# A vision transformer block on eight cores: inputs laid out as blocks, a new order around the softmax, and the first experts divided otherwise

## The chip, the cores and the metric

The kernel runs on one Trainium2 chip with all 8 of its cores. Each core takes 4 of the 32 images and does the whole computation for them; the cores exchange nothing. The metric is the time of the slowest core in microseconds (us).

A core has TensorE (PE, multiplications; PEld is its weight load), VectorE (DVE), ScalarE (ACT), GpSimd (POOL) and SyncE (SP), each with its own instructions in order, and 16 DMA engines. Here they meet only in semaphores that the kernel sets and waits for by hand.

## The reference

Each image of 3 × 128 × 128 is cut into 64 patches of 768 numbers.

```python
h = patches @ W_proj.T + b_proj                     # (32, 64, 192)
h = concat([cls_tok, h], axis=1)                    # (32, 65, 192)
h = h + attention(layernorm(h))                     # 12 heads of 64, causal
h = h + ffn(layernorm(h))
# attention: scores = q @ k.T / 8, position a sees positions <= a; softmax; @ v; @ W_O + b_O
# ffn: shared expert + 8 routed experts (silu(x @ w1.T) * (x @ w3.T)) @ w2.T, inner size 128;
#      routing: sigmoid scores, 4 groups of 2, the best 2 groups, then the best 2 experts,
#      weights divided by their sum
```

## The kernel before

A core's 4 × 64 = 256 patch rows are two tiles of 128 (`t` = 0, 1), two images each. The class rows are the same in all images until the output, since position 0 sees only itself, so they are computed once beside the tiles; TC = 257 columns are the two tiles and that one row. All is in f32 but for the fillers and the causal mask.

**Start.** SP issues every large load in one queue (L212 to L229): six chunks of `first` (projection weights and tile 0's pixels side by side, one chunk for each 128 of the 768 inputs), `pixels1` in two halves with `crows` (class token) between them, then `wv`, `wqk`, `small`, `wv_t`, `wo`, `bout`, `wffn`, `w2`. ACT issues `bproj`. PE first runs fillers (`keep_warm`, L288, 128 x 512 multiplications whose result nobody reads), then `embed` (L292) chunk by chunk as each lands, with fillers between, `projection_bias` (L296, a row of ones by `bproj`), and the second tile. DVE takes the statistics (`deviation`), POOL the power −1/2 (`inverse_deviation`, L249), ACT copies `h0`, DVE normalises to `xn`, PE turns it (`turn`, L305, L306), and ACT copies it to `x1` and, with the class token's column subtracted (`cneg`), to `xv`. From `xv` come values and keys, from `x1` queries.

**Attention.** Four units `u` of 128 query rows by six heads: 0 and 1 are tiles 0 and 1 with the first six heads, 2 and 3 the same with the last six. For each: scores on PE (L327, L337), `shift` on DVE (L742, L744: maximum, subtraction), `exp` on ACT, `sums` and `probabilities` on DVE (L750, L753, L758), `turn_p` on PE (L367), `keep_p` on ACT (L640), `values` on PE (L378), `keep_z` on ACT (L646) and DVE (L793), and `project` on PE (L387). `values_first` (L346) and `values_rest` (L352) make v of a tile. `class_values`, `class_rows` and `class_output` carry the class token through the attention; DVE's part of `class_output` (L780 to L787) also adds it to `h0`, which `residual` needs.

**Experts.** `residual` adds, DVE and POOL normalise, `repeat_h1` (ACT, L611) doubles the last 64 columns, which `normalise` reads, PE turns tile 0, and `hidden_first` and `hidden_rest` (L394, L399) of experts 0 to 2 run on tile 0's columns while tile 1 is still being normalised; then follow tile 1's turn, the gate (`gate_first` L415, `gate_rest` L420, in three groups of columns: tile 0, tile 1, class row), and the rest of the columns of the three experts. `silu_of` (ACT, L657) and `product` (DVE, L843) make `hid`, `down(e)` (L431) multiplies by `w2`, and `gather` (DVE, L851, L854) adds up. The routing is 16 small DVE steps, `product` of the first three experts between them. From expert 3 on PE alternates two experts' `hidden` with two `down`.

Every engine's order is written out by hand as a list of calls. PE's around the change:

```python
            pe.wait_ge(q_kept, HH + 1)
            pe.wait_ge(p_done, 1)
            turn_p(0)
            values_first(1)
            pe.wait_ge(q_kept, HP)
            pe.wait_ge(k_kept, 4)
            pe.wait_ge(s_shifted, 2)
            scores(2, 3)
```

Of the kernel before, what the change touches and what calls it, by code (L numbers as in the profile page):

```python
# [9 lines left out]
ACT = mybir.ActivationFunctionType  # L10
AX_X = mybir.AxisListType.X

P = 128
# [7 lines left out]
def vit_tower(nc, w_and_x0, x_1, w_qk, w_v, w_v_turned, w_o, w_ffn, w_2, smalls, b_out_rows, b_proj, cls_rows, out):  # L21
# [6 lines left out]
    D = out.shape[1]  # L28
    KC = w_and_x0.shape[1]
# [3 lines left out]
    HD = HP * P  # L33
# [15 lines left out]
    with ExitStack() as ctx:  # L49
        def sb(name, shape, dt=F32):  # L50
            return ctx.enter_context(nc.sbuf_tensor(name, shape, dt))

        def sem(name):
            return ctx.enter_context(nc.semaphore(name))
# [7 lines left out]
        ones = sb("ones", [1, P])  # L62
# [20 lines left out]
        bproj = sb("bproj", [1, D])  # L83
# [47 lines left out]

        d_first = [sem(f"d_first{c}") for c in range(KC)]
        d_x1 = [sem(f"d_x1_{c}") for c in range(2)]
# [3 lines left out]
        d_cls, d_bproj, d_wvt, d_small, d_bout, d_wo, d_w2, stored = (sem(n) for n in (  # L137
            "d_cls", "d_bproj", "d_wvt", "d_small", "d_bout", "d_wo", "d_w2", "stored"))
        consts, ones_set, ident_set, pick_set = (sem(n) for n in ("consts", "ones_set", "ident_set", "pick_set"))
# [28 lines left out]
        def token_bank(t):  # L168
            return bank[t]
# [39 lines left out]
        @block.sync  # L209
        def _(sp):  # L210
            for c in range(KC):
                sp.dma_start(first[:, c, :], w_and_x0[:, c, :]).then_inc(d_first[c], 16)  # L212
            sp.dma_start(pixels1[:, 0:3, :], x_1[:, 0:3, :]).then_inc(d_x1[0], 16)
            sp.dma_start(crows[:], cls_rows).then_inc(d_cls, 16)
            sp.dma_start(pixels1[:, 3:6, :], x_1[:, 3:6, :]).then_inc(d_x1[1], 16)
            sp.dma_start(wv[:, 0:HD], w_v[:, 0:HD]).then_inc(d_wv[0], 16)
            sp.dma_start(wv[:, HD:], w_v[:, HD:]).then_inc(d_wv[1], 16)
            for half in range(2):
                sp.dma_start(wqk[:, half, 0:QKA], w_qk[:, half, 0:QKA]).then_inc(d_qk[2 * half], 16)
                sp.dma_start(wqk[:, half, QKA:], w_qk[:, half, QKA:]).then_inc(d_qk[2 * half + 1], 16)  # L220
                if half == 0:
                    sp.dma_start(small[:], smalls).then_inc(d_small, 16)
                    sp.dma_start(wv_t[:], w_v_turned).then_inc(d_wvt, 16)
            sp.dma_start(wo[:], w_o).then_inc(d_wo, 16)
            sp.dma_start(bout[:], b_out_rows).then_inc(d_bout, 16)
            for i in range(3):
                e = slice(3 * i, 3 * i + 3)
                sp.dma_start(wffn[:, e, :], w_ffn[:, e, :]).then_inc(d_ffn[i], 16)
            sp.dma_start(w2[:], w_2).then_inc(d_w2, 16)  # L229

            sp.wait_ge(c_stored, 1)
            sp.dma_start(out[0:IMG, :], c_out[:]).then_inc(stored, 16)
            for t in range(NT):
                sp.wait_ge(y_kept, NT * (NE - 1) + t + 1)
                sp.dma_start(out[IMG + t * P:IMG + (t + 1) * P, :], acc[:, t, :]).then_inc(stored, 16)
            sp.wait_ge(stored, 48)

        @block.gpsimd
        def _(pool):
            steps = [0]  # L240
# [24 lines left out]
            step(nc.gpsimd.memset(pick[:], 0.0))  # L265
            for g in range(4):
                step(nc.gpsimd.memset(pick[32 * g:32 * g + 1, :], 1.0))
            pool.sem_inc(pick_set, 1)
# [16 lines left out]
        def _(pe):  # L285
            def keep_warm(n, dst):
                for _ in range(n):
                    pe.matmul(dst[:], warm, nc.const_aps.tensor(1.0, [P, 512], BF16), start=True, stop=True)  # L288

            def embed(t, c):  # L290
                pixels = (pixels0, pixels1)[t]
                return pe.matmul(token_bank(t)[:, 0:D], pixels[:, c, :], wproj[:, c, :],  # L292
                                 start=(c == 0 and t == 0), stop=(c == KC - 1))

            def projection_bias(t):
                pe.matmul(token_bank(t)[:, 0:D], ones[:], bproj[:], start=(t == 1), stop=False)  # L296

            def class_column(dst):
                for part in range(2):
                    mm = pe.matmul(dst[:, part:part + 1], c_xn2[:, part * P:(part + 1) * P], ones[:, 0:1],  # L300
                                   start=True, stop=True)
                mm.then_inc(c_col2, 1)
# [298 lines left out]
        def _(act):  # L601
# [73 lines left out]
            keep_p(0)  # L675
            keep_q(4)
            keep_q(5)
            exp(2)
# [21 lines left out]
            nc.scalar.activation(unused[:], ones[0:1, 0:1], ACT.Silu)  # L700
# [6 lines left out]
        def _(dve):  # L707
# [154 lines left out]

            dve.wait_ge(consts, 1)
# [5 lines left out]
            dve.wait_ge(tok_done, 1)  # L869
            deviation(0, token_bank(0)[:, 0:D], mv1, stats1, ln1)  # L870
            dve.wait_ge(d_cls, 16)
            class_deviation(c_row, c_mv, c_stats, c_step)
            dve.wait_ge(h0_full, 1)
            normalise(0, h0[:, 0, :], mv1, ln1, xn1)
# [5 lines left out]

            dve.wait_ge(tok_done, 2)
# [138 lines left out]
```

## Time and profile before

| | us |
|---|---|
| median of 3 runs | 73.91 (73.13 to 75.77) |
| profiled execution | 74.64 |
| its slowest core's span (core 3) | 72.9 |
| spans of the other cores | 70.8 to 71.1 |
| busy, core 3: PE, DVE, ACT, POOL | 65.0, 39.4, 18.8, 7.8 |
| DMA: bytes, mean rate | 7.48 MB, 103 GB/s |

The span of a core runs from its first to its last instruction; the time of the execution is somewhat longer. PE's busy time contains the fillers. Loads are all done by 28 us.

### The profile page before, as it was taken

The numbers are of one execution on the slowest core, as the hardware profiler recorded it, in microseconds if no ns is written. First come the engines' busy times: TensorE is split into PE (matmuls) and PEld (weight loads), VectorE is DVE, ScalarE is ACT, GpSimd is POOL, SyncE is SP. The second block draws the span as 40 slices with busy tenths as digits, with TensorE's granted clock in tenths as the row PEclk, the third lists the DMA queues.
The fourth block names the chain that finished last, engine by engine and source line by source line (L and its number), as shares of the span: only waits on it lengthen the run. The fifth ranks groups of instructions, "written<-read, shape, count | busy, mean of one in ns | idle before, by whom it ended". The sixth has DMA issues, their size and how long they took to land.

```text
span 72.9 us, 1430 instructions; the slowest of 8 cores (70.8 to 72.9 us)
## 1 busy us (share of the span) xinstructions
PE 65.0 (89%) x544; PEld 46.6 (64%) x544; DVE 39.4 (54%) x125; ACT 18.8 (26%) x50; POOL 7.8 (11%) x29
## 2 busy tenths in 40 slices
PE   5999699989999996998858699999989999999950
PEld 2354368655767855655648468889777877957430
DVE  0400038433949799499591775204199862907860
ACT  3300011244024074349350320137320404021100
POOL 5200006084006000000000323000000000000000
PEclk9999999999999999999999999995599999999999
DMA  0878899999999971000000000000000000000003
GB/s 3 232 143 177 241 284 330 312 258 308 342 318 319 337 294 65 4 9 0 0 0 9 0 0 0 0 0 0 0 0 0 0 9 0 0 0 4 0 2 108
DMA packets 3616, 7.48 MB, mean 103 GB/s; under 512 B 533, under 2 KB 2458, under 8 KB 3610
## 3 DMA queue, kind: packets, MB, share of 16 engines
q1 hardware_dynamic: 3608, 7.40, 34.2%
q8 instruction: 4, 0.07, 0.4%
q14 instruction: 2, 0.02, 0.1%
q10 hardware_dynamic: 2, 0.00, 0.0%
HBM read 7.20 MB, written 0.20 MB: 102 GB/s over the span
## 4 chain that ended last, share of the span: by engine, by line
PE 68%; DVE 14%; DMA 8%; issue 3%; SPq 2%; ACT 2%
PE bank L394 13%; PE bank L431 10%; DMA first<-w_and_x 8%; PE bank L399 7%; PE bank L387 6%; PE bank L311 6%; PE bank L292 4%; PE bank L346 4%; DVE s L744 3%; DVE smax L742 3%; PE bank L288 3%; PE bank L317 2%; PE bank L337 2%; DVE z L793 2%; SPq L212 2%
## 5 line engine op out<-in xcount | busy, mean ns | idle before, releaser
L288 PE MATMUL bank<-const-bfloat16-1.0 128*128 128x512 bf16 x26 | 9.4, 470 | 0.8 <-PEq L1009 0.8
L394 PE MATMUL bank<-x,wffn 128*128 128x257 f32 (+2 forms) x48 | 9.9, 361 | 0.1
L394 PEld LDWEIGHTS bank<-x,wffn 128*128 128x128 f32 x48 | 8.2, 217 | 1.1 <-issue 0.6
L431 PE MATMUL bank<-w,hid 128*128 128x192 f32 x36 | 7.5, 343 | 0.2 <-DVE hid L843 0.2
L431 PEld LDWEIGHTS bank<-w,hid 128*128 128x128 f32 x36 | 5.7, 189 | 2.1 <-issue 1.3
L843 DVE TENSOR_TENSOR hid<-bank,silu 128x257 f32<-128x257 f32 x9 | 3.8, 420 | 5.9 <-ACT silu L657 5.9
L854 DVE SCALAR_TENSOR_TENSOR acc<-bank,cw,acc 128x192 f32<-128x192 f32 x16 | 5.9, 411 | 1.6 <-PE bank L431 1.6
L657 ACT ACTIVATE silu<-bank 128x257 f32<-128x257 f32 x9 | 3.4, 385 | 11.9 <-PE bank L399 11.7
L387 PE MATMUL bank<-wo,z 128*128 128x192 f32 x24 | 4.6, 335 | 1.7 <-DVE z L793 1.7
L399 PE MATMUL bank<-x,wffn 64*128 64x257 f32 (+2 forms) x48 | 5.8, 376 | 0.0
L249 POOL TENSOR_TENSOR mv<-mv,power 128x1 f32<-128x1 f32 x4 | 2.2, 558 | 29.2 <-DVE mv L720 29.2
L288 PEld LDWEIGHTS bank<-const-bfloat16-1.0 128*128 128x128 bf16 x26 | 2.8, 115 | 3.9 <-issue 3.7
L387 PEld LDWEIGHTS bank<-wo,z 128*128 128x128 f32 x24 | 3.8, 189 | 2.3 <-ACT z L646 1.8
L399 PEld LDWEIGHTS bank<-x,wffn 64*128 64x128 f32 x48 | 4.1, 218 | 1.4 <-issue 1.2
L716 DVE BATCH_NORM_STATS2 stats<-bank 128x6 f32<-128x192 f32 x2 | 0.7, 366 | 7.7 <-PE bank L292 7.7
L311 PE MATMUL bank<-x,wqk 128*128 128x256 f32 x12 | 3.8, 396 | 0.0
L292 PE MATMUL bank<-first 128*128 128x192 f32 x12 | 3.1, 343 | 0.6 <-DMA first<-w_and_x 0.6
L311 PE MATMUL bank<-xv,wqk 128*128 128x256 f32 x12 | 3.7, 388 | 0.0
L636 ACT ACTIVATE s<-s 128x390 f32<-128x390 f32 x4 | 2.1, 528 | 5.7 <-DVE s L744 5.7
L604 ACT COPY h<-bank 128x192 f32<-128x192 f32 x2 | 0.6, 319 | 11.2 <-DVE stats L716 11.2
L626 ACT ACTIVATE q<-bank,small 128x256 f32<-128x256 f32 x6 | 2.5, 472 | 3.8 <-PE bank L317 3.8
L292 PEld LDWEIGHTS bank<-first 128*128 128x128 f32 x12 | 2.1, 190 | 1.9 <-DMA first<-w_and_x 1.5
(122 smaller groups left out, 101.4 us busy)
## 6 DMA issues: line engine op xcount, KB each, us to landing
wffn<-w_ffn SPq DMA_DIRECT2D x3, 576.0 KB, 13.6
first<-w_and_x SPq DMA_DIRECT2D x6, 160.0 KB, 5.3
w<-w SPq DMA_DIRECT2D x1, 864.0 KB, 15.8
wqk<-w_qk SPq DMA_DIRECT2D x2, 384.0 KB, 9.1
wv_t<-w_v_turned SPq DMA_DIRECT2D x1, 576.0 KB, 9.2
wo<-w_o SPq DMA_DIRECT2D x1, 576.0 KB, 11.5
pixels<-x SPq DMA_DIRECT2D x2, 192.0 KB, 7.0
wv<-w_v SPq DMA_DIRECT2D x1, 384.0 KB, 7.7
```

The source lines that it names most:

```text
L288: pe.matmul(dst[:], warm, nc.const_aps.tensor(1.0, [P, 512], BF16), start=True, stop=True)
L292: return pe.matmul(token_bank(t)[:, 0:D], pixels[:, c, :], wproj[:, c, :], start=(c == 0 and t == 0), stop=(c == KC - 1))
L311: pe.matmul(pair_place(jj, kind), w, (x1, xv)[kind][:, 0, :], start=(PAIR_SIDE[jj] == 0 or jj == HH), stop=False, skip_group_check=True)
L346: pe.matmul(value_bank(t, half)[:, 0:HD // 2], xv[:, 0, ts], wv[:, half * (HD // 2):(half + 1) * (HD // 2)], start=True, stop=False)
L387: mm = pe.matmul(project_bank(t)[:, 0:D], z[:, j, t, :], wo[:, j, :], start=(j == 0), stop=(j == HP - 1))
L394: pe.matmul(hidden_bank(e, n)[:, cols], wffn[:, e, n * P:(n + 1) * P], x2[:, 0, cols], start=True, stop=False, skip_group_check=True)
L399: mm = pe.matmul(hidden_bank(e, n)[:, cols], wffn[rows, e, 2 * P:3 * P], x2[rows, 1, cols], start=False, stop=True, skip_group_check=True)
L431: mm = pe.matmul(y_place(e, t), hid[:, e, t * P:(t + 1) * P], w2[:, e, :], start=True, stop=True)
L626: nc.scalar.activation(q[:, jj, :], pair_place(jj, 0), ACT.Identity, bias=bq[:, jj:jj + 1]).then_inc(q_kept, 1)
L657: nc.scalar.activation(silu[:, e % 3, :], hidden_bank(e, 0)[:, 0:TC], ACT.Silu).then_inc(silu_done, 1)
L843: nc.vector.tensor_tensor(hid[:, e, :], hidden_bank(e, 1)[:, 0:TC], silu[:, e % 3, :], ALU.mult).then_inc(f_prod, 1)
L854: ins = nc.vector.scalar_tensor_tensor(out=acc[:, t, :], in0=y, scalar=cw[:, t, e:e + 1], in1=acc[:, t, :], op0=ALU.mult, op1=ALU.add)
```

## The change

- `w_and_x0`, `w_qk`, `w_v`, `w_ffn` are laid out in memory so that each transfer reads one unbroken block: the rests of `w_qk` and `w_v` become arrays of their own, `first` comes as three blocks of two chunks, `pixels1` in one transfer.
- `crows` is issued by ACT, ahead of `bproj`. The bias is no longer ones (1 row) by `bproj` (1 row) but `pick` (128 rows, ones in rows 0, 32, 64, 96) by a `bproj` tile of 128 rows that DVE clears and whose row 0 is loaded. `pick` is set first on POOL.
- PE's start: both biases after the first pair of chunks; fillers are fewer (26 in all before, 18 after); `turn(0)` directly behind the second tile.
- DVE does the class token's statistics before tile 0's; ACT copies `xv` of tile 0 before `h0` of tile 1.
- Around the softmax: `values_first(1)` before `turn_p(0)`; ACT's `keep_p(0)` after the last two q; `class_output` on PE after `turn_p(2)`; `values(3)` before `project(1)`; on DVE `keep_z(1)` and `keep_z(2)` after `probabilities(3)`, then `class_output`.
- Experts: 0 and 1 are divided by tiles, 2 runs whole behind them; the gate of tile 0 runs with the first half; ACT's `repeat_h1(1)` comes before the class column.

```diff
-            for c in range(KC):
-                sp.dma_start(first[:, c, :], w_and_x0[:, c, :]).then_inc(d_first[c], 16)
-            sp.dma_start(pixels1[:, 0:3, :], x_1[:, 0:3, :]).then_inc(d_x1[0], 16)
-            sp.dma_start(crows[:], cls_rows).then_inc(d_cls, 16)
-            sp.dma_start(pixels1[:, 3:6, :], x_1[:, 3:6, :]).then_inc(d_x1[1], 16)
-            sp.dma_start(wv[:, 0:HD], w_v[:, 0:HD]).then_inc(d_wv[0], 16)
-            sp.dma_start(wv[:, HD:], w_v[:, HD:]).then_inc(d_wv[1], 16)
+            for c in range(KC // 2):
+                sp.dma_start(first[:, 2 * c:2 * c + 2, :], w_and_x0[c]).then_inc(d_first[c], 16)
+            sp.dma_start(pixels1[:], x_1).then_inc(d_x1, 16)
+            sp.dma_start(wv[:, 0:HD], w_v).then_inc(d_wv[0], 16)
+            sp.dma_start(wv[:, HD:], w_v_rest).then_inc(d_wv[1], 16)
...
@@ gpsimd
-            nc.gpsimd.memset(ones[:], 1.0).then_inc(ones_set, 1)
+            step(nc.gpsimd.memset(pick[:], 0.0))
+            for g in range(4):
+                step(nc.gpsimd.memset(pick[32 * g:32 * g + 1, :], 1.0))
+            pool.sem_inc(pick_set, 1)
...
+            inverse_deviation(c_mv[:, 1:2], c_step, 3)
             inverse_deviation(mv1[:, 0, 1:2], ln1[0], 3)
-            inverse_deviation(c_mv[:, 1:2], c_step, 3)
...
@@ tensor
-                pe.matmul(token_bank(t)[:, 0:D], ones[:], bproj[:], start=(t == 1), stop=False)
+                pe.matmul(token_bank(t)[:, 0:D], pick[:], bproj[:], start=(t == 1), stop=False)
...
-            for c in range(KC):
+            for c in range(KC // 2):
                 pe.wait_ge(d_first[c], 16)
-                mm = embed(0, c)
-                if c == 3:
-                    pe.wait_ge(ones_set, 1)
+                embed(0, 2 * c)
+                mm = embed(0, 2 * c + 1)
+                if c == 0:
+                    pe.wait_ge(pick_set, 1)
                     pe.wait_ge(d_bproj, 16)
-                    projection_bias(0)
-                if c < 5:
-                    keep_warm((2, 1, 1, 1, 1)[c], bank[3])
-            mm.then_inc(tok_done, 1)
-            projection_bias(1)
-            keep_warm(2, bank[3])
-            for c in range(2):
-                pe.wait_ge(d_x1[c], 16)
-                for i in range(3):
-                    mm = embed(1, 3 * c + i)
-                if c == 0:
+                    for t in range(NT):
+                        projection_bias(t)
+                elif c == 1:
                     keep_warm(2, bank[3])
             mm.then_inc(tok_done, 1)
             keep_warm(1, bank[3])
+            pe.wait_ge(d_x1, 16)
+            for c in range(KC):
+                mm = embed(1, c)
+            mm.then_inc(tok_done, 1)
...
+            values_first(1)
             pe.wait_ge(q_kept, HH + 1)
             pe.wait_ge(p_done, 1)
             turn_p(0)
-            values_first(1)
...
             values(1)
-            pe.wait_ge(c_rows_kept, 1)
-            pe.wait_ge(pick_set, 1)
-            class_output()
             pe.wait_ge(p_done, 3)
             turn_p(2)
+            pe.wait_ge(c_rows_kept, 1)
+            class_output()
             pe.wait_ge(p_kept, 3)
             values(2)
...
             project(2)
+            pe.wait_ge(p_kept, 4)
+            values(3)
             pe.wait_ge(s_shifted, 4)
             project(1)
-            pe.wait_ge(p_kept, 4)
-            values(3)
...
-            for e in range(3):
+            for e in range(2):
                 hidden_first(e, early)
+            pe.wait_ge(h1_done, 2)
+            gate_first(0)
             pe.wait_ge(c_out_kept, 3)
             pe.wait_ge(c_step2, 5)
             class_column(class_bank)
-            for e in range(3):
+            for e in range(2):
                 hidden_rest(e, early, False)
+            gate_rest(0)
...
-            gate_first(0)
             gate_first(2)
             pe.wait_ge(x2_kept, 2)
             gate_first(1)
-            for g in range(NG):
-                mm = gate_rest(g)
-            mm.then_inc(gate_done, 1)
-            for e in range(3):
+            gate_rest(1)
+            gate_rest(2).then_inc(gate_done, 1)
+            for e in range(2):
                 hidden_first(e, late)
-            for e in range(3):
+            for e in range(2):
                 hidden_rest(e, late, True)
+            hidden_first(2, slice(0, TC))
+            hidden_rest(2, slice(0, TC), True)
             down(0)
@@ scalar
-            act.dma_start(bproj[:], b_proj).then_inc(d_bproj, 16)
+            act.dma_start(crows[:], cls_rows).then_inc(d_cls, 16)
+            act.wait_ge(bproj_clear, 1)
+            act.dma_start(bproj[0:1, :], b_proj).then_inc(d_bproj, 16)
...
-            keep_h0(1)
             act.wait_ge(cneg_kept, 1)
             keep_xv(0)
+            keep_h0(1)
...
-            keep_p(0)
             keep_q(4)
             keep_q(5)
+            keep_p(0)
...
             keep_x2(0)
+            repeat_h1(1)
             act.wait_ge(c_col2, 1)
...
-            repeat_h1(1)
...
@@ vector
+            nc.vector.memset(bproj[:], 0.0).then_inc(bproj_clear, 1)
...
-            keep_z(1)
             sums(3)
             probabilities(3)
+            keep_z(1)
+            keep_z(2)
             class_output()
-            keep_z(2)
             residual(0)
```

On DVE, `class_deviation` of `crows`, `c_col` and `cneg` also move, from around `normalise(0, ...)` to ahead of the wait for `tok_done` 1.

## Rows read from the trace of the kernel before

**Rows 1.** Spans and mean granted clock of the cores
```profile
core 0: 71.1 us, clock 1.000
...
core 3: 72.9 us, clock 0.977
```

**Rows 2.** Chain of waits, core 0, start: start us, us, what
```profile
12.28 0.99 PE bank L292 x6
...
14.42 1.53 PE bank L346 x4
```

**Rows 3.** Timeline, core 3, start: start us, busy us, instructions, idle time before
```profile
0.74 2.74 SPq L212 DMA_DIRECT2D first<-w_and_x  x6
...
0.78 4.50 PE L288 MATMUL bank<-const-bfloat16-1.0 128*128 128x512 bf16 x11 [0.78 <-PEq L1009]
...
8.48 0.59 PE L296 MATMUL bank<-bproj,ones 1*128 1x192 f32 x2
...
14.14 0.32 ACT L604 COPY h<-bank 128x192 f32<-128x192 f32 x1 [3.01 <-DVE stats L716]
```

**Rows 4.** DMA issues, core 0: count, KB each, median us to landing
```profile
pixels<-x SPq DMA_DIRECT2D x2, 192.0 KB, 6.7
...
wv<-w_v SPq DMA_DIRECT2D x1, 384.0 KB, 8.6
```

**Rows 5.** Windows, core 3: busy by engine, granted clock, DMA share, GB/s
```profile
2.50:3.00 0.50, 0.50 (x3) 0.22 (x2) 0.28 (x2) 0.02 (x1) 0.12 (x1) 1.00 0.99 297
...
4.00:4.50 0.50, 0.50 (x2) 0.15 (x1) 0.00 (x0) 0.00 (x0) 0.00 (x0) 1.00 0.62 85
```

**Rows 6.** Timeline, core 3, ahead of the second scores
```profile
27.93 0.52 PE L367 MATMUL bank<-ident,pn 128*128 128x128 f32 x3 [0.71 <-DVE pn L758]
...
28.28 1.46 PE L346 MATMUL bank<-wv,xv 128*128 128x384 f32 x4
...
28.86 0.85 ACT L626 ACTIVATE q<-bank,small 128x256 f32<-128x256 f32 x2
...
30.86 0.56 DVE L742 TENSOR_REDUCE smax<-bank 128x6 f32<-128x390 f32 x1 [0.86 <-PE bank L337]
```

**Rows 7.** Chain of waits, core 3, the projections
```profile
38.53 2.19 PE bank L387 x12
40.72 0.58 PE bank L378 x24
...
41.83 1.21 PE bank L387 x6
```

**Rows 8.** Chain of waits, core 0, last projection to the first `down` and behind it
```profile
42.60 0.11 PE bank L305
...
43.38 1.57 PE bank L394 x12
...
45.48 0.87 PE bank L399 x12
...
48.44 1.53 PE bank L394 x12
...
51.33 0.92 PE bank L431 x4
52.24 1.73 PE bank L394 x8
53.98 1.07 PE bank L399 x8
```

**Rows 9.** Chain of waits, core 3, the gate and the experts' second half
```profile
48.11 0.76 PE bank L420 x6
48.88 2.58 PE bank L394 x12
```

**Rows 10.** Timeline, core 3, second tile's normalised rows and ACT's table load
```profile
46.30 0.41 DVE L724 TENSOR_SCALAR xn<-h,mv 128x256 f32<-128x256 f32 x1 [1.49 <-ACT h L611]
...
49.12 1.28 ACT L700 ACT_TABLE_LOAD   x1
```

More of the change, by code:

```diff
@@ L18, with vit_tower @@
 SUM_EPS = 1e-06
-def vit_tower(nc, w_and_x0, x_1, w_qk, w_v, w_v_turned, w_o, w_ffn, w_2, smalls, b_out_rows, b_proj, cls_rows, out):
+def vit_tower(nc, w_and_x0, x_1, w_qk, w_qk_rest, w_v, w_v_rest, w_v_turned, w_o, w_ffn, w_2, smalls, b_out_rows, b_proj, cls_rows, out):
     D = out.shape[1]
-    KC = w_and_x0.shape[1]
+    KC = x_1.shape[1]
     DR = D - P
@@ L61, in vit_tower @@
         causal_b = sb("causal_b", [P, SU], BF16)
-        ones = sb("ones", [1, P])
         warm = nc.const_aps.tensor(1.0, [P, P], BF16)
@@ L82, in vit_tower @@
         c_row, c_column = crows[:, 0:D], crows[:, D:D + 2]
-        bproj = sb("bproj", [1, D])
+        bproj = sb("bproj", [P, D])
         bout = sb("bout", [P, D])
@@ L130, in vit_tower @@
         y_part = sb("y_part", [P, D])
-        d_first = [sem(f"d_first{c}") for c in range(KC)]
-        d_x1 = [sem(f"d_x1_{c}") for c in range(2)]
+        d_first = [sem(f"d_first{c}") for c in range(KC // 2)]
         d_qk = [sem(f"d_qk{n}") for n in range(4)]
@@ L136, in vit_tower @@
         d_ffn = [sem(f"d_ffn{i}") for i in range(3)]
-        d_cls, d_bproj, d_wvt, d_small, d_bout, d_wo, d_w2, stored = (sem(n) for n in (
-            "d_cls", "d_bproj", "d_wvt", "d_small", "d_bout", "d_wo", "d_w2", "stored"))
-        consts, ones_set, ident_set, pick_set = (sem(n) for n in ("consts", "ones_set", "ident_set", "pick_set"))
+        d_x1, d_cls, d_bproj, d_wvt, d_small, d_bout, d_wo, d_w2, stored = (sem(n) for n in (
+            "d_x1", "d_cls", "d_bproj", "d_wvt", "d_small", "d_bout", "d_wo", "d_w2", "stored"))
+        consts, bproj_clear, ident_set, pick_set = (sem(n) for n in ("consts", "bproj_clear", "ident_set", "pick_set"))
         pool_step = sem("pool_step")
@@ L210, in _ @@
         def _(sp):
-            for c in range(KC):
-                sp.dma_start(first[:, c, :], w_and_x0[:, c, :]).then_inc(d_first[c], 16)
-            sp.dma_start(pixels1[:, 0:3, :], x_1[:, 0:3, :]).then_inc(d_x1[0], 16)
-            sp.dma_start(crows[:], cls_rows).then_inc(d_cls, 16)
-            sp.dma_start(pixels1[:, 3:6, :], x_1[:, 3:6, :]).then_inc(d_x1[1], 16)
-            sp.dma_start(wv[:, 0:HD], w_v[:, 0:HD]).then_inc(d_wv[0], 16)
-            sp.dma_start(wv[:, HD:], w_v[:, HD:]).then_inc(d_wv[1], 16)
+            for c in range(KC // 2):
[3 more added lines that the diff above has]
+            sp.dma_start(wv[:, HD:], w_v_rest).then_inc(d_wv[1], 16)
             for half in range(2):
-                sp.dma_start(wqk[:, half, 0:QKA], w_qk[:, half, 0:QKA]).then_inc(d_qk[2 * half], 16)
-                sp.dma_start(wqk[:, half, QKA:], w_qk[:, half, QKA:]).then_inc(d_qk[2 * half + 1], 16)
+                sp.dma_start(wqk[:, half, 0:QKA], w_qk[half]).then_inc(d_qk[2 * half], 16)
+                sp.dma_start(wqk[:, half, QKA:], w_qk_rest[half]).then_inc(d_qk[2 * half + 1], 16)
                 if half == 0:
@@ L226, in _ @@
             for i in range(3):
-                e = slice(3 * i, 3 * i + 3)
-                sp.dma_start(wffn[:, e, :], w_ffn[:, e, :]).then_inc(d_ffn[i], 16)
+                sp.dma_start(wffn[:, 3 * i:3 * i + 3, :], w_ffn[i]).then_inc(d_ffn[i], 16)
             sp.dma_start(w2[:], w_2).then_inc(d_w2, 16)
@@ L261, in _ @@
             pool.sem_inc(consts, 1)
+            inverse_deviation(c_mv[:, 1:2], c_step, 3)
             inverse_deviation(mv1[:, 0, 1:2], ln1[0], 3)
-            inverse_deviation(c_mv[:, 1:2], c_step, 3)
             inverse_deviation(mv1[:, 1, 1:2], ln1[1], 3)
[L265 to L268, printed above, removed]
             nc.gpsimd.memset(g_best[:, :, NR:NR + 1], SUM_EPS)
@@ L295, in projection_bias @@
             def projection_bias(t):
-                pe.matmul(token_bank(t)[:, 0:D], ones[:], bproj[:], start=(t == 1), stop=False)
+                pe.matmul(token_bank(t)[:, 0:D], pick[:], bproj[:], start=(t == 1), stop=False)
             def class_column(dst):
                 for part in range(2):
-                    mm = pe.matmul(dst[:, part:part + 1], c_xn2[:, part * P:(part + 1) * P], ones[:, 0:1],
+                    mm = pe.matmul(dst[:, part:part + 1], c_xn2[:, part * P:(part + 1) * P], pick[0:1, 0:1],
                                    start=True, stop=True)
@@ L699, in _ @@
                                  ).then_inc(gate_exp, 1)
-            nc.scalar.activation(unused[:], ones[0:1, 0:1], ACT.Silu)
+            nc.scalar.activation(unused[:], c_mv[0:1, 0:1], ACT.Silu)
             for e in range(NE):
@@ L868, in _ @@
                                   causal[:].unsqueeze(1).to_broadcast([P, 2 * HH, NK])).then_inc(consts, 1)
-            dve.wait_ge(tok_done, 1)
-            deviation(0, token_bank(0)[:, 0:D], mv1, stats1, ln1)
             dve.wait_ge(d_cls, 16)
             class_deviation(c_row, c_mv, c_stats, c_step)
-            dve.wait_ge(h0_full, 1)
-            normalise(0, h0[:, 0, :], mv1, ln1, xn1)
             dve.wait_ge(c_step, 4)
@@ L879, in _ @@
             nc.vector.tensor_scalar(cneg[:], c_col[:], -1.0, None, ALU.mult).then_inc(cneg_kept, 1)
+            dve.wait_ge(tok_done, 1)
+            deviation(0, token_bank(0)[:, 0:D], mv1, stats1, ln1)
+            dve.wait_ge(h0_full, 1)
+            normalise(0, h0[:, 0, :], mv1, ln1, xn1)
             dve.wait_ge(tok_done, 2)
@@ L977, with blocks @@
     w_proj = np.broadcast_to(chunks(np.asarray(L0_tok_W_proj).T), (cores, 128, len(L0_tok_W_proj.T) // 128, D))
-    w_and_x0 = np.ascontiguousarray(np.concatenate([w_proj, xt[..., :128]], 3))
+    def blocks(a, n):
+        return np.ascontiguousarray(a.reshape(a.shape[0], 128, n, -1, a.shape[-1]).transpose(0, 2, 1, 3, 4))
+    w_and_x0 = blocks(np.concatenate([w_proj, xt[..., :128]], 3), 3)
     x_1 = np.ascontiguousarray(xt[..., 128:])
@@ L993 @@
         "x_1": x_1[0],
-        "w_qk": np.concatenate([qk_first, qk_rest], 2),
-        "w_v": np.concatenate([w_v[:128], v_rest], 1),
+        "w_qk": qk_first.transpose(1, 0, 2),
+        "w_qk_rest": qk_rest.transpose(1, 0, 2),
+        "w_v": w_v[:128],
+        "w_v_rest": v_rest,
         "w_v_turned": w_v.reshape(D, hp, 128).transpose(2, 1, 0),
         "w_o": chunks(np.asarray(L0_attn_W_O).reshape(nh * dh, D)),
-        "w_ffn": np.concatenate([w1[:128], w3[:128], np.concatenate([w1[128:], w3[128:]], 0)], 2),
+        "w_ffn": blocks(np.concatenate([w1[:128], w3[:128], np.concatenate([w1[128:], w3[128:]], 0)], 2)[None], 3)[0],
         "w_2": np.concatenate([np.asarray(L0_ffn_sw2)[None], np.asarray(L0_ffn_w2)]).transpose(2, 0, 1),
```

## The prediction, made before the changed kernel was run

> **What bounds the kernel now.** I read the spans of the cores first [rows 1]. The profiled execution took 74.64 us, 1.74 us more than the span of its slowest core, core 3, with 72.9 us and a mean clock of 0.977. Core 0, with 71.1 us, ran at full clock throughout; had every core done so, the time would be about 71.1 + 1.74 = 72.8 us. The median of the three runs, 73.91, lies 0.73 us under the profiled one and between the two. My sums are differences between stretches; I take them from 73.9.
>
> Next the chain of waits. It begins with pieces of `first` landing; then PE (TensorE) embeds both tiles, on core 0 until 12.28 + 0.99 = 13.27 us, and the values begin at 14.42 [rows 2]. A good part of PE's time until then is filler. Around the softmax the chain goes back and forth between VectorE (DVE) and PE [rows 6, 7]. From the last projection on it is PE nearly alone [rows 8]. So three things are to be asked: when data lands, what DVE and PE wait for around the softmax, and how much PE has to do before the first `down`.
>
> **Part 1, the start.** Six transfers of 160 KB (rows of 1,280 bytes) become three of 320 KB (rows of 2,560), `pixels1` becomes one, and `crows` goes from eighth place in SP's queue to ACT's. Six issues take SP 2.74 us, so 0.46 each [rows 3]. `pixels1`, last half issued at about 0.74 + 8 × 0.46 = 4.4, is now out at 2.1, `wv` at 2.6 instead of 4.9.
>
> *If transfers are no limit*, PE's own work decides. The 11 fillers end at 5.28 [rows 3]. Then: first pair of chunks 0.65 (a tile of six takes twice 0.97 to 0.99 [rows 2], so 0.33 a chunk), both biases 1.1 (0.59 at most each [rows 3]), second pair 0.65, two fillers 0.43, third pair 0.65, one filler 0.2, second tile 1.95: end of embedding at 10.9 us.
>
> *If the blocks gain nothing*, the last half of `pixels1` lands some 6.7 us after its issue as now, at 11.2 or a little later [rows 4]: the bytes ahead of it are the same. One semaphore now covers both halves, so all 1.95 us come behind it: 13.2 to 13.6 us, a loss of up to 0.3.
>
> Which end? The windows show 297 GB/s at 2.5 us and 85 GB/s at 4.0 us, the engines busy 0.62 of the time, with the same small rows and with all six issues out before 3.5 us [rows 5]. So something other than orders was missing; larger blocks with half as many descriptors can mend that, but the 297 shows that the row's size alone is no limit. I take a point halfway: embedding ends at 12.1, a gain of 1.2 us (bounds −0.3 and 2.4).
>
> The Trainium skill (DMA: Bandwidth & Descriptors, "Why small descriptors are slow (HBM only)") has a descriptor pay about 3 cycles on top of one per 32 bytes. That is 43 cycles for 40 at 1,280 bytes, so halving the count would give less than 4%, an estimate from that page, and by it this part is nearly nothing. The row at 2.5 us agrees with it; the one at 4.0 us does not.
>
> Behind the embedding one filler goes (0.2 us), and ACT no longer copies tile 1's `h0` (14.14 us, after an idle time for DVE's statistics [rows 3]) ahead of `xv`: another 0.2. That copy then ends about when it did. So the values begin 1.6 us sooner, at 12.8 (bounds 0 and 2.8). `wv` must keep up: on core 0 it took 8.6 us to land, to 13.5 [rows 4]; it is now issued 2.3 us sooner. I count no stall, with no margin to speak of. The stretch behind is PE back to back.
>
> Costed at nothing: `pick` is set first on POOL (five steps, some 1.2 us more ahead of the constants, which are wanted at 13 us). DVE now stands for `crows` ahead of tile 0's statistics. Landed by 6 us, its own work of some 2 us ends before PE has tile 0 at 8.7; landed at 7, tile 0's statistics come a few tenths late, still under the second tile's embedding, behind which `turn(0)` is queued. PE stands for `bproj` after the first pair; it is one row, issued at about 1.3 us, after DVE has cleared the tile.
>
> **Part 2, the second scores.** Before, PE stands 0.71 us until `pn` is ready, then `turn_p(0)` (0.52) and `values_first(1)`, which ends at 28.28 + 1.46 = 29.74; the scores follow at once. ACT copies `pt` between q(3) and the last two q, which end at 28.86 + 0.85 = 29.71 [rows 6]. After: `values_first(1)` begins about 0.8 us sooner in PE's gap and ends at 28.45, `turn_p(0)` at 29.0; ACT has the last q at 28.3. The scores come at 29.0, **0.75 us sooner**. DVE stands 0.86 us before it takes them [rows 6], so it follows in full. The moved `keep_p(0)` ends near 29.6, ahead of `values(0)` behind the scores.
>
> **Part 3, softmax to projection.** DVE's `sums(3)` and `probabilities(3)` no longer wait behind `keep_z(1)`, and `class_output` stands behind `keep_z(2)`, which today ends just ahead of project(2) at 38.53 [rows 7]. With 0.75 us off, pn(2) ends at 33.9 and pn(3) at 35.2 (three DVE operations, 1.3 us). PE: project(0) until 34.0, values(1) 34.5, `turn_p(2)` 35.0, class output 35.6; values(2) also waits for ACT's copy of `pt` (0.5 us) and ends at 36.15. `keep_z(2)` ends at 36.5, project(2) starts at 36.7: **1.8 us sooner in all**, 1.05 of it from here. DVE's class output (four operations of about 0.3 us) lies under project(2) (half of 2.19).
>
> `values(3)` now precedes `project(1)`. Today project(3) stands 0.53 us behind it (40.72 + 0.58 to 41.83 [rows 7]). After, DVE reaches `keep_z(3)` behind residual and deviation at 39.2 and ends at 39.5, project(1) ends at 39.6: **0.35 us** gained. Parts 2 and 3 give 2.2 us (bounds 1.2, if the new order ahead of values(2) costs a microsecond, and 2.4).
>
> **Part 4, the first experts.** On core 0 project(3) ends at 42.60 = E and `down(0)` starts at 51.33 = E + 8.73 [rows 8]. Now ACT stands for the class column ahead of `repeat_h1(1)`, and DVE stands 1.49 us for that [rows 10]; moved ahead, the copy is no limit, and PE's queue decides. From E + 0.78: first half of two experts 1.57 × 8/12 = 1.05, tile 0's gate 0.25, class column 0.53 (45.48 − 43.38 − 1.57), rest 0.87 × 8/12 = 0.58, gate rest 0.25 (a third of 0.76 [rows 9]). So turn(1) at E + 3.44, now E + 3.8 (right behind the rest, 45.48 + 0.87 = 46.4). From there to the late half takes 2.0 us (to 48.44); a gate rest less gives 1.77, the other gate work lying under ACT's copy of `x2`: E + 5.2. Late half of two experts 1.53 × 8/12 + 0.58 = 1.6, third expert whole (1.73 + 1.07) / 2 = 1.4: `down(0)` at E + 8.2. Now PE stands from 50.84 to 51.33 for silu and product; the third expert covers that. silu(0) follows ACT's table load (1.28 us [rows 10]) and product(0) ends near E + 7.85, ahead of `down(0)` by 0.35. Gain 0.5, and 0.15 more since the first `down` runs closed up: **0.65 us** (bounds 0.2 and 0.8).
>
> **Sum.** 1.6 + 2.2 + 0.65 = 4.45 us: 73.9 − 4.45 = 69.4, and 0.1 off for a dip of the clock that may go: 69.3.
>
> **Rivals.**
> - *The blocks gain nothing*: start gain 0, so 70.9 us. For it the 297 GB/s with small rows, against it the 85. The skill's rule above leads here.
> - *A new wait takes part 3's gain*: `turn_p(2)` and class output stand before values(2). If `keep_z(2)` comes at 37.6, 1.1 us are lost: 70.4, with the first rival 72.0.
> - *Slower: the clock at its low level.* On core 3 twelve multiplications took 2.58 us against core 0's 1.53 [rows 8, 9]. Eight fillers are removed at the start; if PE stands for data and the clock falls from 2.4 to 1.2 GHz in the dense stretch behind, each us of work costs about 0.7 more. It takes over 8 us of such work to lose 6 and pass 75.4. Against it: core 0 kept full clock through all its waits [rows 1], and the later stretches get denser.
>
> **Numbers.** Forecast 0.64 (its own range 67.6 to 70.3), blocks nothing 0.18, new wait 0.12, trouble that leaves it within 2% 0.03, slower 0.03. Eight in ten: from 67.3 (start near its floor, all clocks full) to 71.4 (no start gain and half of part 3 lost). About 2% is what a measurement of this kernel can tell from no change, so faster is under 72.4: faster 0.92, same 0.05, slower 0.03.
>
> **What would show it.** Values beginning at 12.8 (14.4: blocks nothing; under 12: more than thought). No PE gap of 0.7 us ahead of `turn_p(0)`. project(2)'s start to project(3)'s end in 4.15 us instead of 4.5. `xn(1)` no longer released by `repeat_h1`. project(3)'s end to `down(0)` in 8.2 us. Wrong would be: `wv` landing after it is wanted, DVE standing for `crows` when tile 0 is done, PE standing for silu at `down(0)`, or a clock under 1 in several cores.

## The result, and the profile after

| | before | changed |
|---|---|---|
| median of 5 runs | 74.24 us | 71.56 us |
| ratio | | 0.9575, 95% interval 0.9454 to 0.9696 |
| span of a core at full clock, median over all executions | 70.7 to 70.9 | 66.9 |
| core executions with a mean clock under 0.98 | 46 of 336 | 19 of 56 |

The change makes the kernel faster by 4.3% by the ratio, some 3.1 us. A core that keeps its clock gains more, 3.8 us; the rest is given back, because the time is that of the slowest of eight cores. The ratio is taken between executions that were not slowed on one die, while the last two rows count every execution of which each core's clock and span are known (for the kernel before the ones beside the experiments below), without one of 82.03 us here and one of 79.36 us of `three_divided` below, in which the cores of a whole die ran at mean clocks of 0.81 to 0.92.

Spans and clocks of the cores of the changed kernel's profiled execution (70.35 us); they answer to [rows 1]:

```profile
core 0: 66.5 us, clock 1.000
core 1: 68.5 us, clock 1.000
...
core 4: 68.3 us, clock 0.969
...
core 6: 68.1 us, clock 0.973
```

Three cores are late, for two reasons: core 1's pixels land late, cores 4 and 6 lose their clock.

The chain of waits on core 0 of the changed kernel, start us, us, what, cut to the pieces that are read below:

```profile
2.12 7.22 DMA pixels<-x
9.34 0.04 issue
9.39 2.22 PE bank L286 x12
...
12.44 1.53 PE bank L340 x4
...
24.78 1.49 PE bank L340 x4
26.27 0.33 PE bank L361 x3
26.60 0.29 PE bank L321 x4
...
34.22 1.21 PE bank L381 x6
35.43 0.51 PE bank L372 x24
35.94 2.38 PE bank L381 x12
38.32 0.11 PE bank L299
...
39.09 1.13 PE bank L388 x8
40.22 0.12 PE bank L409 x2
40.34 0.53 PE bank L294 x4
40.87 0.65 PE bank L393 x8
41.52 0.12 PE bank L414 x2
...
43.39 1.09 PE bank L388 x8
44.48 0.65 PE bank L393 x8
45.13 1.06 PE bank L388 x4
46.19 0.63 PE bank L393 x4
46.83 0.85 PE bank L425 x4
```

The values begin at 12.44 us, not 14.42 [rows 2]. In the kernel before, core 0 waited last for a chunk of `first`, and PE had 4.6 us of its own work behind it until 13.27 us:

```profile
2.59 6.04 DMA first<-w_and_x
...
9.81 0.52 PE bank L296 x2
10.33 0.54 PE bank L288 x2
10.87 0.97 PE bank L292 x6
11.84 0.43 PE bank L288 x2
```

In the changed kernel it waits last for `pixels1`, which lands at 9.34 us, and has 2.22 us behind it. Fillers and bias (1.7 us of the 4.6, with one filler of 0.22 at 9.27) no longer stand there. So the start gains by what PE has behind the last landing as well as by the landings. `values_first(1)` (L340), `turn_p(0)` (L361) and the second scores (L321) follow each other without a gap, where PE had stood 0.71 us [rows 6]. project(2), values(3), project(1), project(3) take 4.10 us from 34.22 to 38.32, where it was 4.51 from 38.53 to 43.04 [rows 7]. From project(3)'s end to `down(0)` it is 46.83 − 38.32 = 8.51 us, was 8.73 [rows 8].

Over the eight cores of the two profiled executions, in medians: values begin at 12.8 us, were 14.4 (−1.6); values to tile 0's second turn 25.9 us, were 28.2 (−2.3); from there to `down(0)` 8.51 us, were 8.73 (−0.2); from there to the end 19.67, were 19.74 (−0.1). The last three lengths hardly differ between the cores that keep their clock. The first does: it varies by 2.1 us over the cores of the changed kernel, and its median lies between 13.9 and 14.4 us in the profiles of the five kernels with the old start, between 12.8 and 13.2 in the four that have the changed start whole. So the start is worth 1.6 us in this pair of profiles and somewhat less elsewhere, and a difference of 0.4 us between full-clock spans can come from when the data lands.

Now what is given back. The changed kernel's core 4 in the same stretch, as windows (busy by engine, granted clock, DMA share, GB/s) and as chain:

```profile
43.00:44.00 1.00, 1.00 (x8) 0.96 (x8) 0.04 (x1) 0.25 (x2) 0.00 (x0) 0.84 0.00 0
44.00:45.00 1.00, 1.00 (x6) 1.00 (x6) 0.80 (x4) 1.00 (x1) 0.00 (x0) 0.50 0.00 0
...
47.00:48.00 1.00, 1.00 (x6) 0.61 (x6) 0.93 (x5) 0.27 (x1) 0.00 (x0) 0.95 0.00 0
```

```profile
43.70 1.99 PE bank L388 x8
45.69 1.16 PE bank L393 x8
46.85 1.20 PE bank L388 x4
```

At 43.7 us the clock falls from 2.4 to 1.2 GHz, and the eight multiplications that take 1.09 us on core 0 take 1.99. It comes right behind the gate, the class column, the turn and the wait for `x2`, in which PE has small multiplications and one idle wait of 0.34 us. Core 3 of the kernel before loses its clock at the same place [rows 9], and so do all the cores with a mean clock under 0.98 in the profiles of the other versions, but for the last experiment below: in each the stretch from the turn to `down(0)` is the one that is longer. It costs a core some 1.6 us, and in some executions twice that.

### The profile page after: what moved, and what is told of

Read it like the earlier page. It is cut to its first block, busy times and chain, and to the rows that moved or that the text cites. A ratio compares the mean times of both kernels' runs of the same rounds, so it can differ in the third digit from the quotient of the medians.

```text
span 68.5 us, 1393 instructions; the slowest of 8 cores (66.4 to 68.5 us)
## 1 busy us (share of the span) xinstructions
PE 61.2 (89%) x528; PEld 43.7 (64%) x528; DVE 39.4 (57%) x126; ACT 18.6 (27%) x50; POOL 7.6 (11%) x28
## 4 chain that ended last, share of the span: by engine, by line
PE 73%; DMA 14%; DVE 4%; ACT 2%; SPq 2%; issue 2%; ACTq 0%
DMA pixels<-x 14%; PE bank L388 12%; PE bank L425 10%; PE bank L305 8%; PE bank L393 7%; PE bank L381 7%; PE bank L340 4%; PE bank L311 4%; PE bank L286 3%; PE bank L372 2%; PE bank L331 2%; PE bank L361 2%; SPq L210 2%; DVE s L739 2%; DVE smax L737 2%
## 5 line engine op out<-in xcount | busy, mean ns | idle before, releaser
L388 PE MATMUL bank<-x,wffn 128*128 128x257 f32 (+2 forms) x44 | 9.1, 348 | 0.1
L388 PEld LDWEIGHTS bank<-x,wffn 128*128 128x128 f32 x44 | 7.1, 190 | 1.3 <-issue 0.6
L282 PE MATMUL bank<-const-bfloat16-1.0 128*128 128x512 bf16 x18 | 6.1, 471 | 0.8 <-PEq L1010 0.8
L393 PEld LDWEIGHTS bank<-x,wffn 64*128 64x128 f32 x44 | 3.4, 186 | 1.6 <-issue 1.3
L282 PEld LDWEIGHTS bank<-const-bfloat16-1.0 128*128 128x128 bf16 x18 | 2.0, 115 | 3.0 <-issue 2.7
L340 PE MATMUL bank<-wv,xv 128*128 128x384 f32 x8 | 3.1, 508 | 0.2 <-ACT xv L609 0.2
## 6 DMA issues: line engine op xcount, KB each, us to landing
wffn<-w_ffn SPq DMA_DIRECT2D x3, 576.0 KB, 14.3
```

Source lines behind the costliest of these rows:

```text
L340: pe.matmul(value_bank(t, half)[:, 0:HD // 2], xv[:, 0, ts], wv[:, half * (HD // 2):(half + 1) * (HD // 2)], start=True, stop=False)
L388: pe.matmul(hidden_bank(e, n)[:, cols], wffn[:, e, n * P:(n + 1) * P], x2[:, 0, cols], start=True, stop=False, skip_group_check=True)
L393: mm = pe.matmul(hidden_bank(e, n)[:, cols], wffn[rows, e, 2 * P:3 * P], x2[rows, 1, cols], start=False, stop=True, skip_group_check=True)
```

## The experiments

**Fillers in the sparse stretch**, `gap_fill`:

```diff
             gate_first(2)
+            keep_warm(2, bank[0])
             pe.wait_ge(x2_kept, 2)
```

> The changed kernel with two fillers (128 x 512 multiplications) put where TensorE stands for the copy of tile 1's x2, between the gate's class part and its tile-1 part. Theory C (clock): what keeps the changed kernel's slowest core behind core 0's 66.5 us is that two to four cores fall to the 1.2 GHz level at the experts' second half, after a stretch in which TensorE has little to do (gate, class column, turn, the wait for x2). Two fillers of 0.21 us lie in the 0.45 us gap, so a core at full clock is no slower (span 66.5 to 66.9 by start), and cores with a mean clock under 0.98 become fewer than the some 2 in 8 of the changed kernel: median about 69.5 to 70.5 us against 70.4 to 71.6. Rival D (the dips have nothing to do with this stretch, they come from the load of the chip): as many cores dip, the time is that of the changed kernel, and if the fillers spill out of the gap 0.1 us more.

Measured: median 69.77 us, ratio to before 0.9498 (0.9386 to 0.9609); 2 of 32 core executions under 0.98, full-clock spans 67.1. Theory C holds, D falls. In time alone the gain is not clear: this interval and that of the change overlap. The timeline of PE on `halves_fill`'s core 0, which has the same fillers (start us, busy us), shows where they lie:

```profile
41.67 0.29 PE L411 MATMUL bank<-small,x 128*128 128x8 f32 x2
41.81 0.59 PE L284 MATMUL bank<-const-bfloat16-1.0 128*128 128x512 bf16 x2
42.30 0.39 PE L411 MATMUL bank<-small,x 128*128 128x8 f32 x2
```

They lie between the gate's class part and its tile-1 part, which must wait for ACT anyway, and they cost nothing: from the turn to `down(0)` it is 8.51 us with them and without. The Trainium skill (TensorE: Matmul & The Clock Gate, "What's actually happening") says that the throttled clock is the default and activity releases it; the runs agree, 2 in 32 with fillers against 19 in 56.

**The same fillers in the kernel before**, `before_fill`:

```diff
             gate_first(2)
+            for _ in range(4):
+                pe.matmul(bank[1][:, 256:512], warm, nc.const_aps.tensor(1.0, [P, 256], BF16), start=True, stop=True,
+                          skip_group_check=True)
             pe.wait_ge(x2_kept, 2)
```

> The kernel before with four fillers of 256 columns in the same gap, ahead of the gate's tile-1 part, nothing else. Theory C: fewer dips than 9 of 56, median 72.6 to 73.0 us instead of 73.7 (undisturbed cores stay at 70.7). Rival D: same share of dips, same time or 0.1 us more.

These fillers write in the bank in which the gate's sums are being formed, and the kernel's output is no longer right; the same instructions run. Measured: 73.04 us, ratio 0.9964 (0.9925 to 1.0003); none of 80 core executions under 0.98, against 18 of 152 of the kernel before beside it. Full-clock spans 70.8. C again for the clock. The median is 0.55 us lower, but the interval of the ratio reaches 1, so a gain in time is not shown.

**Experts undone**, `three_divided`:

```diff
-            for e in range(2):
+            for e in range(3):
                 hidden_first(e, early)
-            pe.wait_ge(h1_done, 2)
-            gate_first(0)
...
+            gate_first(0)
             gate_first(2)
...
-            hidden_first(2, slice(0, TC))
-            hidden_rest(2, slice(0, TC), True)
```

> The changed kernel with the experts' part undone on TensorE: three experts divided by tiles and the whole gate after tile 1's turn, as before; ACT's early repeat_h1 stays. My forecast put 0.65 us on this part; the trace of the changed kernel shows project(3)'s end to the first down in 8.5 us on core 0 against 8.7, so undoing it should cost 0.1 to 0.3 us on an undisturbed core. Theory C: the stretch ahead of tile 1's turn is denser again (12 + 12 multiplications instead of 8 + 8 and the gate's), so fewer cores fall to the low level; the time of the slowest core may then be lower than with the change. Rival D: as many cores dip as with the change and the time is 0.1 to 0.3 us longer.

Measured: 70.90 us, ratio 0.9652 (0.9526 to 0.9779); full-clock spans 67.3 against 66.9. Most of these 0.4 us are not the experts': its values began at 13.2 us, where those of the change began at 12.8, and the edit comes later. From the turn to `down(0)` it is 8.62 us against 8.51, from there to the end 19.73 against 19.67, so the part on PE is worth 0.2 us; the other 0.1 between 8.62 and 8.73 stays, with ACT's early `repeat_h1(1)`. 11 of 40 core executions under 0.98, little less than with the change: the moved expert is not what thins out the stretch, and this much of theory C falls.

**Experts alone**, `experts_only`: the kernel before with that edit made and ACT's `repeat_h1(1)` ahead of the class column.

```diff
             keep_x2(0)
+            repeat_h1(1)
             act.wait_ge(c_col2, 1)
             nc.scalar.copy(x2[:, :, TP], class_bank[:, 0:2]).then_inc(c_col2_kept, 1)
-            repeat_h1(1)
```

> The kernel before with part 4 alone: two experts divided by tiles, the third whole, tile 0's gate early, ACT's early repeat_h1. On undisturbed cores 0.3 to 0.4 us shorter (70.7 to 70.4). So far every variant of the changed kernel without fillers had a third of its cores below a mean clock of 0.98, whichever single part was undone, the kernel before one in eight. Theory E (part 4 or the early repeat_h1, the only thing that all of them share with the changed kernel, is what makes the clock fall more often): a third of the cores dips here too, and the time is 0.1 us shorter at most or longer than before. Rival F (several parts each do it, through what stands ahead of the sparse stretch): the share stays nearer one in eight.

Measured: median 73.55 us beside 73.44, ratio 0.9912 (0.9877 to 0.9947); full-clock spans 70.3 beside 70.9. From the turn to `down(0)` it is 8.51 us, was 8.73, and 0.1 less behind it: 0.3 us in all, the rest of the 0.6 is an earlier landing. 11 of 96 under 0.98, where the kernel before beside it had 19 of 128, so theory E falls; but 8 of the 11 lost it for twice as long and had spans of 74.0 to 74.1 us.

**Softmax undone and alone**, `softmax_old` and `softmax_only` (the edit in the first; the other is its reverse in the kernel before):

```diff
-            values_first(1)
             pe.wait_ge(q_kept, HH + 1)
             pe.wait_ge(p_done, 1)
             turn_p(0)
+            values_first(1)
...
+            keep_p(0)
             keep_q(4)
             keep_q(5)
-            keep_p(0)
...
+            keep_z(1)
             sums(3)
             probabilities(3)
-            keep_z(1)
-            keep_z(2)
             class_output()
+            keep_z(2)
```

PE's `class_output` and `values(3)` go back too.

> The changed kernel with parts 2 and 3 undone: turn_p(0) ahead of values_first(1), keep_p(0) between the q, class_output ahead of turn_p(2), project(1) ahead of values(3), and DVE's old order. By the traces these parts brought 2.3 us of the values-to-turn distance (28.2 us before, 25.9 after), so undisturbed cores should need 69.2 us instead of 66.9. On the clock: the changed kernel had 19 of 56 core executions with a mean clock under 0.98, the kernel before 9 of 56, and undoing the experts' division left 17 of 48. Theory S (the shorter softmax stretch moves the sparse gate stretch, or takes away dense work ahead of it, and so raises the share of cores that fall to the low level): share back near 9 of 56. Rival T (the start does, with its fillers gone): share stays near a third.

> The kernel before with parts 2 and 3 alone (softmax order). Undisturbed cores: 70.7 - 2.3 = 68.4 us, forecast 2.2. Theory E: dips at the rate of the kernel before, one core in eight, so about 71.3 us. Rival F: a quarter or more of the cores dips.

Measured: `softmax_old` 73.82 us, ratio 0.9948 (0.9883 to 1.0013), full-clock spans 69.2, so 2.3 us; 34 of 104 under 0.98. `softmax_only` 71.61 us, ratio 0.9786 (0.9728 to 0.9843), full-clock spans 68.6 beside 70.9, 2.3 us again; 20 of 48 under 0.98. The profiles say the same to a few hundredths: values to turn 28.17 and 25.88 us. The price is sure. On the clock, the softmax part raises the share by itself, and without it the rest does.

**The old start**, `start_old`: the kernel before with softmax and experts parts.

> The kernel before with parts 2 to 4 of the change (softmax order, experts, ACT's early repeat_h1) and the old start with six chunks, all fillers and crows on SP. Undisturbed cores: 70.7 - 2.3 - 0.4 = 68.0 us, so the start alone is worth 68.0 - 66.9 = 1.1 us; my forecast had 1.6. Theory T (the start makes the clock fall more often): the share of dipped cores is back near 9 of 56. Rival S (the softmax part does): it stays near a third.

Measured: 71.31 us, ratio 0.9733 (0.9663 to 0.9802); full-clock spans 68.45, so the start is worth 1.5 us by the spans; 10 of 32 under 0.98. T falls.

**The layout**, `first_strided` and `six_blocks`: the same three transfers from the old layout, and six transfers of unbroken blocks.

```diff
-                sp.dma_start(first[:, 2 * c:2 * c + 2, :], w_and_x0[c]).then_inc(d_first[c], 16)
+                sp.dma_start(first[:, 2 * c:2 * c + 2, :], w_and_x0[:, 2 * c:2 * c + 2, :]).then_inc(d_first[c], 16)
```

```diff
-            for c in range(KC // 2):
-                sp.dma_start(first[:, 2 * c:2 * c + 2, :], w_and_x0[c]).then_inc(d_first[c], 16)
+            for c in range(KC):
+                sp.dma_start(first[:, c:c + 1, :], w_and_x0[c]).then_inc(d_first[c], 16)
```

> The changed kernel with w_and_x0 laid out in memory as before (rows of 7,680 bytes) and read in the same three transfers of 2,560-byte pieces; all else is kept. Theory L (the layout in blocks brings the data sooner): first lands up to 1 us later on most cores, values begin at 13 to 14 us instead of 12.3 to 13.1. Theory N (only fewer and larger transfers, issued sooner, count): landing within 0.3 us of the changed kernel's, same time.

> The changed kernel with first in six blocks of one chunk, 160 KB each, unbroken in memory, rows of 1,280 bytes, a semaphore each. It separates the layout from the number and row size of the transfers. Theory L (unbroken blocks are what helps): undisturbed cores near 66.9 us plus what three more issues cost (1.4 us later for pixels1's issue), at most 67.5. Theory W (wider rows and fewer transfers are what helps): like or worse than first_strided, 67.4 us and above, first landing as in the kernel before.

Measured: `first_strided` 71.29 us, ratio 0.9735 (0.9591 to 0.9879), full-clock spans 67.4, values beginning at 12.6 to 13.5. `six_blocks` 70.57 us, ratio 0.9629 (0.9572 to 0.9685), full-clock spans 67.2, values at 12.9 to 14.2. Under 0.98 were 15 of 32 and 11 of 40. `gap_fill`, which has the changed start and was timed side by side with `first_strided`, has spans of 67.1, so unbroken blocks are worth 0.3 to 0.5 us of the start's 1.5, and rows of 2,560 bytes instead of 1,280, with three issues less, at most 0.3. Both are of the size by which the landings vary, and neither is more than likely. Six blocks land `pixels1` at 3.5 + 6.3 = 9.8 us on most cores, some 0.3 us later than three, though it is issued 1.4 us later: most of the earlier issue buys nothing. What is left, about 1 us, stands with fillers and biases moved out of PE's way, `xv` ahead of `h0`, and the other transfers; no run takes these apart.

**Two halves**, `pixels_halves`, and with the fillers, `halves_fill`:

```diff
-            sp.dma_start(pixels1[:], x_1).then_inc(d_x1, 16)
+            for c in range(2):
+                sp.dma_start(pixels1[:, 3 * c:3 * c + 3, :], x_1[:, 3 * c:3 * c + 3, :]).then_inc(d_xh[c], 16)
...
-            pe.wait_ge(d_x1, 16)
             for c in range(KC):
+                if c % 3 == 0:
+                    pe.wait_ge(d_xh[c // 3], 16)
                 mm = embed(1, c)
```

> The changed kernel with pixels1 loaded in two transfers of 192 KB with a semaphore each, as before, and the six multiplications of tile 1 started on the first half. In the changed kernel the single transfer lands at 9.3 us on core 0 and 11.4 on core 1, and the 2.2 us of tile 1 come wholly behind it. Theory H (the single semaphore costs): the first half lands about 0.7 us before the second, so about 0.7 to 1 us of the embedding moves ahead and the values begin 0.5 to 0.9 us sooner. Rival: both halves land together, since the engines finish unevenly, and one more issue of 0.47 us delays everything behind: no gain, or 0.1 to 0.4 us loss.

> The changed kernel with both pixels1 in halves (undisturbed cores 66.7 instead of 66.9) and the two fillers in the gap ahead of the gate's tile-1 part (2 of 32 cores dipped instead of 19 of 56). If the fillers are what keeps the clock up (theory C), dips stay at some 1 in 16 and the time is about 66.7 + 0.6 for the slowest of eight + 1.8 = 69.1 to 69.5 us. If gap_fill's few dips were luck (rival D), a third of the cores dips and the time is 70.5 us.

Measured: `pixels_halves` 70.79 us, ratio 0.9760 (0.9622 to 0.9898), full-clock spans 66.7; 11 of 32 under 0.98. On an undisturbed core 0.2 us is gained (0.4 against `gap_fill` beside it), less than theory H's 0.5; in the time it can't be seen for the clock. `halves_fill` **68.77 us, ratio 0.9391 (0.9325 to 0.9457)**, full-clock spans 66.6, none of 32 under 0.98. Its cores in the profile:

```profile
core 2: 66.8 us, clock 1.000
...
core 4: 66.0 us, clock 1.000
```

These are its slowest and its fastest: the eight lie 0.8 us apart instead of 2.1, and it is the fastest version measured.

**`crows` back on SP**, `halves_fill_crows`: `halves_fill` with `crows` issued between the two halves.

> halves_fill with crows back on SP's queue, between the two halves of pixels1. The engines are shared, so ACT's queue puts 97 KB ahead of or between the blocks of first. If that delays first (first block 4.0 us from its issue on core 0 now, 2.4 for the first chunk before), the first block lands some 0.3 to 0.5 us sooner and the values begin 0.2 to 0.4 us sooner, 68.5 us. Rival: crows then lands after 9 us, DVE's statistics of tile 0 stand behind its own and xn(0) and cneg come late: values 0 to 0.5 us later, 68.8 to 69.3 us.

Measured: 71.71 us, 2.9 us more than `halves_fill`, though the two were not timed side by side; full-clock spans 68.1, 1.5 us more; 11 of 32 under 0.98. Both guesses were too low. Core 7, DVE and then PE in the timeline, and a window:

```profile
9.47 0.36 DVE L709 BATCH_NORM_STATS2 c_stats<-crows 128x6 f32<-128x192 f32 x1 [4.74 <-DMA crows<-cls_rows]
...
12.82 0.41 DVE L724 TENSOR_SCALAR xn<-h,mv 128x256 f32<-128x256 f32 x1 [0.75 <-POOL mv L248]
```

```profile
13.38 0.43 PE L303 MATMUL bank<-ident,xn 128*128 128x128 f32 x1 [2.02 <-DVE xn L724]
```

```profile
14.00:15.00 1.00, 1.00 (x4) 0.39 (x2) 0.00 (x0) 0.88 (x5) 0.85 (x5) 0.50 1.12 346
```

DVE stands for `crows` until 9.47 us with tile 0's statistics behind it, PE then stands 2.02 us for `xn`, and the clock falls to 1.2 GHz as it starts again, on four of the eight cores between 13.4 and 14.3 us. At the gate, where the fillers are, none of the eight loses it: 8.51 us from the turn to `down(0)` on each. So DVE's new order (class token first) is only good with `crows` on ACT's queue, and my third rival exists: it was one queue's place away.

## Why the prediction was right, and where it missed

The forecast was 69.3 us, 4.6 under 73.9; measured is a ratio of 0.9575, on 73.9 us 70.8. Faster it was, by less than forecast. 70.8 lies above the forecast's own range (67.6 to 70.3) and inside the eight-in-ten range (67.3 to 71.4), while the median of 71.56 itself lies 0.16 above its upper end, beside a kernel before that had 74.24. The 70.8 us also lie next to the 70.9 of the rival in which the blocks gain nothing. That is a coincidence: the values begin 1.6 us sooner, and what is missing was lost in the experts and at the clock.

**Start: 1.6 forecast, 1.6 measured** in the median core's values; `start_old` gives 1.5. That the sum came out is partly luck: the halfway point between the two ends was chosen without a row. I let the embedding end at 12.1, and core 0 reaches that point at 11.6, core 1 at 13.65, since `pixels1` lands at 9.34 and 11.39 us. That spread between cores was not in the forecast. The low rate at 4 us [rows 5] is gone; on core 0 the window of the changed kernel reads:

```profile
4.00:4.50 0.50, 0.50 (x4) 0.20 (x2) 0.47 (x3) 0.00 (x0) 0.00 (x0) 1.00 1.35 266
```

The estimate worked out from the Trainium skill (DMA: Bandwidth & Descriptors, "Why small descriptors are slow (HBM only)"), under 4% for halving the count, is in keeping with `six_blocks`, where the width of the row and three issues together brought at most 0.3 us. That larger blocks would mend the low rate was the reason I gave for the gain; by the runs they are a third of it at most, and PE's shorter work behind the last landing, which I had costed only at the end where transfers are no limit, is part of the rest.

**Softmax: 2.2 forecast, 2.3 measured** three times over. The terms came out: the gap before `turn_p(0)` gone, project(2) 1.9 us sooner against the values, 0.41 instead of 0.35 saved behind it. The rival of a new wait did not come.

**Experts: 0.65 forecast, 0.3 measured** (0.22 up to `down(0)`, 0.07 behind it where I had 0.15). The mis-sized term is the third expert, run whole: I took (1.73 + 1.07) / 2 = 1.4 us from a row of eight multiplications [rows 8]; alone, its four and four take 1.06 + 0.63 = 1.69. The late half of two took 1.74, not 1.6. In the run of four a multiplication of L388 cost 0.27 us, in the run of eight [rows 8] 0.22. The gate's early part took 0.12 us where I had 0.25, which gave 0.26 back. That PE, not silu, decides at `down(0)` was right.

**The clock: this is the step that failed.** I took 0.1 us off "for a dip of the clock that may go". It became more frequent instead, 19 of 56 core executions against 46 of 336, and five of the 19 lost it for twice as long. "A clock under 1 in several cores" stood among the signs of being wrong, and it came. I had looked for it at the start, where fillers were removed, and argued that later stretches get denser; it falls at the gate, as in [rows 1, 9]. With eight cores, a third of them losing 1.6 us each means that nearly every execution has one: all seven whose cores are known, of the kernel before 29 of 42. 70.47 us is the median of the seven, that is 68.7 without the 1.8 us around the span, 1.8 us over the full-clock median of 66.9. In the kernel before that distance is some 1.3 us (73.9 − 1.8 − 70.8), in `halves_fill` 0.4 us. Of my 4.45 us the single cores show 3.8, and 0.7 us of it was lost again here, by the ratio.

What stays open is why the share rose. No single part is the whole cause: undoing start, softmax or experts leaves it between 28 and 33% (change: 34%, kernel before: 14%), and softmax alone raises it to 42%, experts alone does not. All versions without fillers that raise it bring the gate stretch forward by 1.5 us or more, but whether its place in time or the denser work ahead of it matters, no run tells apart. That the clock answers to what PE has in the sparse stretch is shown by the fillers: with them 2 of 144 core executions were under 0.98 in `gap_fill`, `halves_fill` and `before_fill`.

## What to carry to other kernels

Before a stretch is made shorter, look in the cores' clocks for one that already falls now and then: in a program on all cores the time is the worst of eight, and a dip in one core of eight becomes a dip in most executions. Fillers belong in a wait that exists anyway, next to the sparse work, and two of them there cost nothing and brought the dips from 19 in 56 to 2 in 32. When an engine is made to wait for a transfer ahead of critical work, the order and the queue of the transfer belong together: the same order with the transfer in the other queue gave back 2.9 of the 4.8 us that `halves_fill` had gained.

## What the runs showed of the hardware

The changed kernel's core 0 from 40 to 44 us, busy by engine, granted clock, DMA share, GB/s:

```profile
40.00:44.00 4.00, 3.66 (x34) 3.48 (x34) 0.81 (x4) 1.09 (x4) 0.24 (x1) 1.00 0.00 0
```

This is the stretch behind which other cores lose their clock: PE is counted busy for 3.66 of 4 us, with small multiplications and a wait among them (gate, class column). On core 4, which lost its clock at 43.7 us, the same window also has 3.66 us, so in this case the profile's busy share did not tell the two cores apart. The clock also fell behind a plain wait of 2.02 us. Reading a chunk's rows out of a wider array instead of an unbroken block cost 0.3 to 0.5 us on 983 KB at the start, with equal number and size of transfers; the landings vary by as much from profile to profile.
